# Maxima of two heads on two 64-row tiles, and the scores of one head in a ring of three banks

## The diff under test

The products of parts become seven for the second two heads of a unit (six for the first two), in another order of rows: the first three products lie at rows 0 to 47 for heads 0 and 1, and at rows 64 to 111 for heads 2 and 3. The maxima use only these three (48 rows); each step makes one head of either half, into two neighbouring banks, and one VectorE instruction reduces both banks. The scores use all rows, one head per step, in a ring of three banks; each exp covers one head. The loads are cut by halves and into the leading three parts and the rest.

```diff
-QPART = [0, 0, 1, 1, 0, 2]
-KPART = [0, 1, 0, 1, 2, 0]
+QPART = [0, 0, 1, 1, 0, 2, 1]
+KPART = [0, 1, 0, 1, 2, 0, 2]
+LEADING = 3
+ROWS_OF = [[0, 16, 32, 48, 64, 80], [64, 80, 96, 0, 16, 32, 48]]
+MROW = [96, 112]
...
-            self.maxes = [(qt, 0, TOPK, h, 1) for qt in range(S // P) for h in range(G4)]
-            self.ahead = 7
+            self.maxes = [(qt, 0, TOPK, h, 1) for qt in range(S // P) for h in range(2)]
+            self.ahead = 12
...
-                    per = min(G4, QW // w)
-                    self.maxes += [(qt, k0, w, h, per) for h in range(0, G4, per)]
-            self.ahead = 8
+                    per = min(2, QW // w)
+                    self.maxes += [(qt, k0, w, h, per) for h in range(0, 2, per)]
+            self.ahead = 13
...
-                for k, part in enumerate(([("scores", u, g, 0)], [("scores", u, g, 1)], rest)):
-                    slot = span * u + 3 * g + k
+                for k, part in enumerate([[("scores", u, g, hd)] for hd in range(G4)] + [rest]):
+                    slot = span * u + (G4 + 1) * g + k
                     seq += part + [m for at, m in maxima if slot <= at < slot + 1]
...
-RING, WIDE = (4, 5, 7), (4, 5, 7, 0, 1, 2, 3, 6)
+RING, WIDE = (4, 5, 2, 3), (4, 5, 7, 0, 1, 2, 3, 6)
+PAIRED = ("max", "fmax")
+PARTNER = {4: 5, 2: 3, 0: 1, 6: 7}
+RING2, WIDE2 = (4, 2), (4, 2, 0, 6)
+SCORES = (0, 1, 7)
...
-            def load(layer, u, a):
-
+            def load_parts(layer, u, first, n, signal):
+
+                a = u % 3
                 nk = TOPK if layer == 0 else S
                 for src, dst, sel_, w in ((qd, qs, QPART, S), (kd, ks, KPART, nk)):
-                    for r, part in enumerate(sel_):
-                        rows_ = src[part].rearrange("b (g j r) t -> (b g) r j t", g=G4, j=G4)
-                        sp.dma_start(dst[16 * r:16 * r + 16, a, :, 0:w],
-                                     rows_[u, :, :, 0:w])\
-                          .then_inc(qk_in[layer][a], 16)
-
-            def load_group(u, r):
-
-                for src, dst, sel_ in ((qd, qs, QPART), (kd, ks, KPART)):
-                    rows_ = src[sel_[r]].rearrange("b (g j r) t -> (b g) r j t", g=G4, j=G4)
-                    sp.dma_start(dst[16 * r:16 * r + 16, u, :, :], rows_[u]).then_inc(qk_in[1][u], 16)
+                    for half in range(2):
+                        for r in range(first, min(first + n, len(ROWS_OF[half]))):
+                            rows_ = src[sel_[r]].rearrange("b (g j r) t -> (b g) r j t", g=G4, j=G4)
+                            p0 = ROWS_OF[half][r]
+                            sp.dma_start(dst[p0:p0 + 16, a, 2 * half:2 * half + 2, 0:w],
+                                         rows_[u, :, 2 * half:2 * half + 2, 0:w]).then_inc(signal, 16)
+
+            def load_leading(layer, u):
+                load_parts(layer, u, 0, LEADING, qk_in[layer][u % 3])
+
+            def load_rest(layer, u):
+                load_parts(layer, u, LEADING, 4, mrow_in[layer][u % 3])
+
+            def ones_row(first, n):
+                sp.dma_start(ks[MROW[1]:MROW[1] + 1, first:first + n, 2:4, :],
+                             ks[MROW[0]:MROW[0] + 1, first:first + n, 0:2, :]).then_inc(ones_in, 16)
...
-                load(0, 0, 0)
-                load(0, 1, 1)
+                sp.wait_ge(ones_in, 2)
+                ones_row(0, 3)
+                load_leading(0, 0)
+                load_rest(0, 0)
+                load_leading(0, 1)
...
+                load_rest(layer, 1)
                 for v in range(2, NU):
-                    sp.wait_ge(p_free[layer], steps.plan.ne * (v - 2) + 2)
-                    load(layer, v, v % 3)
+                    if v >= 3:
+                        sp.wait_ge(st_mm[layer], G4 * steps.plan.ne * (v - 2))
+                    load_leading(layer, v)
                     mrow(v - 1)
+                    load_rest(layer, v)
...
-                        o = mbf[:, v % 2, hd:hd + per, qt]
+                        o = mbf[:, v % 2, :, qt]
                     else:
-                        o = mA[:, v % 2, hd:hd + per, qt] if k0 == 0 else mB[:, v % 2, hd:hd + per, qt - 4]
-                    nc.vector.tensor_reduce(o, ps[:, bank, 0:per * w].rearrange("p (j k) -> p j k", j=per),
-                                            AX.X, ALU.max).then_inc(free[bank], 1)
+                        o = mA[:, v % 2, :, qt] if k0 == 0 else mB[:, v % 2, :, qt - 4]
+                    o = o.rearrange("p (b j) -> p b j", b=2)
+                    two = ps[:, bank:bank + 2, 0:per * w]
+                    if per == 1:
+                        o = o[:, :, hd]
+                    else:
+                        two = two.rearrange("p b (j k) -> p b j k", j=per)
+                    nc.vector.tensor_reduce(o, two, AX.X, ALU.max).then_inc(free[bank], 1)
...
-                def probs(u, g, pair):
+                def probs(u, g, hd):
                     qh, c, n, q0, w = plan.exps[g]
-                    k = 2 * g + pair
-                    act.wait_ge(st_mm[layer], 2 * ne * u + k + 1)
-                    if pair == 0:
+                    k = G4 * (ne * u + g) + hd
+                    act.wait_ge(st_mm[layer], k + 1)
+                    if hd == 0:
                         act.wait_ge(p_free[layer], ne * u + g + 1)
-                    nc.scalar.activation(pT[0:n, g % 2, 2 * pair:2 * pair + 2, 0:w],
-                                         ps[0:n, 2 * pair:2 * pair + 2, 0:w], ACT.Exp).then_inc(p_in[layer], 1)
-                    if pair == 1:
+                    nc.scalar.activation(pT[0:n, g % 2, hd, 0:w], ps[0:n, SCORES[k % 3], 0:w], ACT.Exp)\
+                      .then_inc(p_in[layer], 1)
...
-                    _, bank, use = at
-                    if use:
-                        pe.wait_ge(free[bank], use)
-                    return bank
-
-                def scores(u, g, pair):
+                    for b, n in at[3]:
+                        pe.wait_ge(free[b], n)
+                    return at[1]
+
+                def scores(u, g, hd):
 
                     qh, c, n, q0, w = plan.exps[g]
-                    a, k = u % 3, 2 * g + pair
-                    if k == 0:
-                        pe.wait_ge(mrow_in[layer][a], 16 * (u // 3) + 16)
-                    if u or k >= 2:
-                        pe.wait_ge(p_in[layer], 2 * ne * u + k - 1)
-                    for j in range(2):
-                        hd = 2 * pair + j
-                        mm = pe.matmul(ps[0:n, 2 * pair + j, 0:w], ks[0:QROWS + 1, a, hd, c * chunk:c * chunk + n],
-                                       qs[0:QROWS + 1, a, hd, qh * QW + q0:qh * QW + q0 + w],
-                                       start=True, stop=True)
-                    mm.then_inc(st_mm[layer], 1)
+                    a, k = u % 3, G4 * (ne * u + g) + hd
+                    if g == 0 and hd == 0:
+                        pe.wait_ge(mrow_in[layer][a], 256 * (u // 3) + 256)
+                    if k >= 3:
+                        pe.wait_ge(p_in[layer], k - 2)
+                    kr = MROW[hd // 2] + 1
+                    pe.matmul(ps[0:n, SCORES[k % 3], 0:w], ks[0:kr, a, hd, c * chunk:c * chunk + n],
+                              qs[0:kr, a, hd, qh * QW + q0:qh * QW + q0 + w],
+                              start=True, stop=True).then_inc(st_mm[layer], 1)
...
                     for j in range(per):
-                        mm = pe.matmul(ps[:, bank, j * w:(j + 1) * w], qs[0:QROWS, a, hd + j, qt * P:(qt + 1) * P],
-                                       ks[0:QROWS, a, hd + j, k0:k0 + w], start=(j == 0),
-                                       stop=not diagonal, skip_group_check=True)
+                        for i2, b in enumerate((bank, PARTNER[bank])):
+                            at2 = 2 * i2 + hd + j
+                            r = slice(64 * i2, 64 * i2 + 16 * LEADING)
+                            mm = pe.matmul(ps[:, b, j * w:(j + 1) * w], qs[r, a, at2, qt * P:(qt + 1) * P],
+                                           ks[r, a, at2, k0:k0 + w], start=(j == 0),
+                                           stop=not diagonal, skip_group_check=True)
                     if diagonal:
                         for j in range(per):
-                            mm = pe.matmul(ps[:, bank, (j + 1) * w - P:(j + 1) * w], identb[:], causal[:],
-                                           start=False, stop=True, skip_group_check=True)
+                            for b in (bank, PARTNER[bank]):
+                                mm = pe.matmul(ps[:, b, (j + 1) * w - P:(j + 1) * w], identb[:], causal[:],
+                                               start=False, stop=True, skip_group_check=True)
                     mm.then_inc(mx_mm[layer], 1)
```

More of the change, by code:

```diff
@@ L92, in sequence @@
     def sequence(self):
-        span = 3 * self.ne
+        span = (G4 + 1) * self.ne
         maxima = sorted([((v - 1) * span - self.ahead + i * span / self.nm, ("max", v, i))
@@ L205, in __init__ @@
```

(70 more changed lines are left out.)

## The program it belongs to

```python
# layer 0: the keys are the top 30% of the rows by a learned importance (307 of 1024)
scores = jnp.einsum('bhqd,bhkd->bhqk', Q, K) / math.sqrt(hd)
scores = jnp.where(sparse_mask[:, None, None, :] == 0, -jnp.inf, scores)
attn = jax.nn.softmax(scores, axis=-1)
out = jnp.einsum('bhqk,bhkd->bhqd', attn, V)
...
# layer 1: causal
att = jnp.einsum('bhqd,bhkd->bhqk', q, k) * SCALE
att = jnp.where(causal[None, None], att, -jnp.inf)
att = jax.nn.softmax(att, axis=-1)
y = jnp.einsum('bhqk,bhkd->bhqd', att, v)
```

## The kernel as it stood

| | before |
|---|---|
| median of 3 runs | 1020.32 us (1019.45 to 1020.88) |
| profiled execution | 1016.43 us, span 1014.7 us |
| TensorE busy | 824.3 us (81%) |
| VectorE busy | 666.4 us (66%) |
| ScalarE busy | 505.2 us (50%) |
| GpSimd busy | 375.5 us (37%) |
| maxima on VectorE (line 930) | 135.4 + 103.5 + 53.7 us, 560 instructions |
| exps on ScalarE (line 1333) | 240.8 us, 288 instructions |
| maxima on TensorE (line 1680) | 183.8 us, 640 matmuls |
| scores on TensorE (line 1641) | 154.8 us, 576 matmuls |
| values on TensorE (line 1658) | 135.0 us, 1152 passes |

### Its profile

How to read it: one execution, slowest core, us unless ns; L and a number is a source line. 1 busy time by engine, 2 the same in 40 slices (tenths; PEclk the granted TensorE clock), 3 DMA queues, 4 the chain that set the end, 5 groups by cost and what they waited for, 6 DMA issues and landing times.

```text
span 1014.7 us, 15887 instructions
## 1 busy us (share of the span) xinstructions
PE 824.3 (81%) x5248; PEld 483.8 (48%) x5248; DVE 666.4 (66%) x1615; ACT 505.2 (50%) x793; POOL 375.5 (37%) x437
## 2 busy tenths in 40 slices
PE   2779789999899777974699999999977499998800
PEld 1345233333476554632244444444534388988700
DVE  3895767777347778696988888888454533346523
ACT  2233166676644786351146666666654156665500
POOL 7677300000007545675122221222117773065065
PEclk9989689999979999997789999999979599999955
DMA  5106925232432343137647666685006799799553
GB/s 150 25 32 123 199 54 78 42 56 28 135 108 80 110 131 100 40 124 140 110 63 160 142 138 114 122 159 146 2 1 257 296 298 286 242 302 283 176 165 103
DMA packets 133216, 135.01 MB, mean 133 GB/s; under 512 B 13936, under 2 KB 116624, under 8 KB 131984
## 3 DMA queue, kind: packets, MB, share of 16 engines
q1 hardware_dynamic: 124032, 107.77, 42.5%
q0 software_dynamic: 9104, 26.23, 8.8%
HBM read 74.03 MB, written 65.82 MB: 138 GB/s over the span
## 4 chain that ended last, share of the span: by engine, by line
PE 53%; DVE 12%; POOL 12%; DMA 8%; issue 7%; ACT 4%; SPq 4%; DVEq 0%; POOLq 0%; ACTq 0%
PE ps L1658 10%; PE ps L1680 9%; PE ps L1641 8%; PE ps L1596 6%; PE ps L1607 5%; POOL sorted_x L814 4%; DMA ks<-k_parts 3%; POOL sorted_x L787 3%; POOL oN L870 3%; PE ps L1583 3%; SPq L517 2%; PE ps L1668 2%; PE ps L1714 2%; DVE mA L930 2%; PE ps L1685 1%
## 5 line engine op out<-in xcount | busy, mean ns | idle before, releaser
L1333 ACT ACTIVATE arena<-ps 128x1024 f32<-128x1024 f32 (+5 forms) x288 | 240.8, 881 | 162.3 <-PE ps L1641 161.0
L1680 PE MATMUL ps<-ks,arena 96*128 96x307 bf16 (+4 forms) x640 | 183.8, 337 | 28.8 <-DMA ks<-k_parts 19.3
L1641 PE MATMUL ps<-arena,ks 97*128 97x512 bf16 (+5 forms) x576 | 154.8, 354 | 5.1 <-DMA arena<-mT 4.9
L930 DVE TENSOR_REDUCE mA<-ps 128x1 f32<-128x512 f32 (+3 forms) x216 | 135.4, 666 | 29.1 <-PE ps L1685 20.2
L1658 PE MATMUL ps<-arena 128*32 128x512 f32 (+5 forms) x1152 | 135.0, 541 | 1.6 <-POOL arena L756 0.5
L1680 PEld LDWEIGHTS ps<-ks,arena 96*128 96x128 bf16 x640 | 57.6, 99 | 155.3 <-issue 48.0
L930 DVE TENSOR_REDUCE mbf<-ps 128x1 bf16<-128x307 f32 x256 | 103.5, 472 | 25.3 <-PE ps L1680 24.7
L1263 DVE COPY tail<-wbig 128x512 f32 x128 | 55.6, 435 | 82.4 <-issue 49.2
L870 POOL DMA_INDIRECT oN<-sorted_y,wk_sb x64 | 62.0, 969 | 95.8 <-DMA sorted_y<-tail 67.1
L754 POOL TENSOR_TENSOR post<-eps 128x1 f32<-128x1 f32 x64 | 12.4, 194 | 195.2 <-ACT arena L1333 195.2
L1596 PE MATMUL ps<-tail 128*128 128x128 f32 x512 | 69.7, 280 | 8.5 <-ACT tail L1532 5.0
(11 more groups left out here) (223 smaller groups left out, 1405.4 us busy)
## 6 DMA issues: line engine op xcount, KB each, us to landing
ks<-sorted_x SPq DMA_DIRECT2D x64, 256.0 KB, 3.9
sorted_y<-tail SPq DMA_DIRECT2D x64, 256.0 KB, 3.1
sorted_x<-wk_sb SPq DMA_DIRECT2D x10, 1280.0 KB, 9.1
arena<-q_parts SPq DMA_DIRECT2D x96, 128.0 KB, 5.3
wbig<-in_e_w SPq DMA_DIRECT2D x8, 1024.0 KB
q_parts<-arena SPq DMA_DIRECT2D x16, 384.0 KB, 3.0
ks<-k_parts SPq DMA_DIRECT2D x48, 128.0 KB, 7.6
sorted_x<-wk_sb SPq DMA_DIRECT2D x2, 1792.0 KB, 11.6
```

The lines of the kernel that those rows point to most:

```text
L930: nc.vector.tensor_reduce(o, ps[:, bank, 0:per * w].rearrange("p (j k) -> p j k", j=per), AX.X, ALU.max).then_inc(free[bank], 1)
L1333: nc.scalar.activation(pT[0:n, g % 2, 2 * pair:2 * pair + 2, 0:w], ps[0:n, 2 * pair:2 * pair + 2, 0:w], ACT.Exp).then_inc(p_in[layer], 1)
L1641: mm = pe.matmul(ps[0:n, 2 * pair + j, 0:w], ks[0:QROWS + 1, a, hd, c * chunk:c * chunk + n], qs[0:QROWS + 1, a, hd, qh * QW + q0:qh * QW ...
L1680: mm = pe.matmul(ps[:, bank, j * w:(j + 1) * w], qs[0:QROWS, a, hd + j, qt * P:(qt + 1) * P], ks[0:QROWS, a, hd + j, k0:k0 + w], start=(j ...
```

## Timing with the edit

Run time went up by 4.5%.

The change made the kernel slower: 1066.0 us (median of 4 runs, 1060.0 to 1075.5) against 1020.6 us, a ratio of 1.045 with a 95% interval of 1.037 to 1.053. The profiled execution took 1068.57 us, its span is 1066.8 us, 52.1 us longer than before's. Some executions of a kernel run more than 1.5% longer than its fastest, at a lower mean granted clock: ratios and intervals here leave them out, medians and ranges do not. The mean granted clock of the changed kernel was 0.867 to 0.892 in its four executions; in seven of the kernel before, timed beside the first experiments, it was 0.897 to 0.909.

What follows compares the result with a forecast made beforehand. TensorE was taken to set the pace; row tiles net nothing (about 4 us gained in layer 1, 4 lost in layer 0), about 4 us come earlier, about 6 are lost to the ring: 1022 us, range 1001 to 1037.

Steps and rivals of the forecast that it cites:

- Row tiles gain about what switching to and from them costs: Maxima steps of both attention layers: over seven units layer 1 gains about 4 us, layer 0 loses about 4.
- full prices: Tile-shape switches around maxima pairs: up to 3.6 us per unit in layer 1 and 2.9 in layer 0.
- the 4 and 4: Row-tiled maxima over seven units: about 4 us gained in layer 1, about 4 lost in layer 0.
- discount: Tile-shape switches in both layers: cost a little less where a step touches the values; no size given.
- TensorE keeps its full clock: Steady part of both attention layers: TensorE sets the pace, 24.30 and 24.77 of 25 us busy at full clock.
- The sum: Whole kernel: row-tile gains and switches, earlier start, VectorE saving and ring loss, together giving 1022 us.
- Two-bank steps only save VectorE time: Maxima steps: VectorE saves a fixed share per pair, counted with the load saving as about 4 us in all.
- The earlier start: First maxima: half the loads stand ahead of them; with VectorE's saving, about 4 us earlier in all.
- The ring of three costs about 6 us in the last units: Last units, without maxima: twice as many exps, and the fourth score waits for the first exp; about 6 us lost.

Runs made afterwards that it cites:

- the first experiments: Six follow-up kernels, each undoing, adding or moving parts of the change, run four times each beside the kernel before; medians 1038.1 to 1096.8 us.

## Review

### Why the prediction was wrong

It said 1022 us, within 1001 to 1037, and slower as the likeliest; 1066 us lies far outside. The main cause of the measured outcome is the clock: TensorE ran layer 0 at half clock for 56 us after its first scores, before for 4 us, and with 20 matmuls put ahead of the first scores, so that they start at full clock, layer 0 took 135.2 us instead of 157.0 (132.9 before the change). That is 21.7 of the 52.1 us between the two profiled executions. The next part, 12.7 us, is waits in layer 1.

- **Row tiles gain about what switching to and from them costs: right in layer 1, closely, and in part by luck.** It estimated 0.09 us in and 0.09 us out, and some 4 us gained over seven units of layer 1. The trace after shows 0.11 and 0.10 us, and a unit takes 31.6 us with row tiles and 32.1 us with the same two-bank steps on the full array: 0.57 us, 4.0 us over seven. (Its full prices, 3.6 and 2.9 us a unit, would leave 1.4 us gained in layer 1 and 6.3 lost in layer 0; the 4 and 4 rest on a discount that it did not work out.) The Trainium skill, TensorEngine Tiling (Array Packing), Key Properties, says that a change of the tiling mode drains the engine. The trace agrees, with some 0.2 us a step. The loss of 4 us in layer 0 could not be read off by itself; at full clock layer 0 was 2.4 us longer than before, with everything else of the change in it.
- **TensorE keeps its full clock: the step that failed.** The sum took its durations from stretches at full clock and held the clock to be the same after. But both layers begin at half clock, behind their first maxima, and the order of work then has to raise it. The kernel before did so in 4 us, the changed one in 56 us, and with row tiles and some stores moved ahead of loads in 40 us. With pauses put ahead of six units, and the start counted, full clock was not reached in four of seven units with row tiles; without them it was reached in all fourteen, once only after 31 us. So long stretches came more often with row tiles, on few units, but they don't need them: a kernel without row tiles was at half clock for 44 us. What decides a single rise stays open.
- **Two-bank steps only save VectorE time: wrong by sign.** The sum had a small gain on VectorE and no wait for banks. With the ring of three alone, maxima in single banks, a unit of layer 1 took 30.2 us; with two-bank maxima 32.1 us, on the same loads and the full array. TensorE's work is 29.4 us of a unit before and after, and it waits 2 us more: a step that holds two banks needs both free, also from a turn that used one of them, and the row of maxima waits for longer reductions. The first maxima of layer 1, up to their row, took 40.7 us instead of 32.5 as well; on the loads of before it was 43.9 us with two-bank maxima and 31.9 with single banks, in part at a lower clock. VectorE did get shorter instructions per head (1221 ns for 2 x 512 against 2 x 685), but TensorE is what sets the pace.
- **The earlier start: wrong by sign in layer 0, right ahead of layer 1.** Half the bytes ahead of the first maxima were to give, with VectorE's saving, about 4 us; the first row of maxima of layer 0 came 5.6 us later. The queue took about 0.46 us for each of six transfers in a row, with 64 KB apiece as with 128 KB, and 38 instead of 24 stand ahead of stores that the start waits for. With those stores moved ahead of 26 of the loads, the first maxima began at 104.7 us instead of 113.3, so the queue did delay them; nothing was gained, since maxima of the next unit then waited 15.3 us for their loads. Ahead of the first maxima of layer 1, TensorE waited 5.4 us for loads instead of 13.6, and the slower two-bank maxima took that gain back.
- **The ring of three costs about 6 us in the last units: right in kind, the size about right.** With the ring alone, 6.1 us more passed after the last row of maxima of layer 1 (305.6 against 299.5 us), and 1.9 us between the layers; what was not in the sum is 0.5 us for every unit of layer 1 as well, in which TensorE was busy for 30.0 us instead of 29.4. The ring alone took 1038.1 us, 2.1% more than before (1.1 to 3.1%), of which its drops of the clock in layer 0 are a part.

### What to carry to other kernels

Where an engine's clock is granted, a sum of durations holds only if the new order of work reaches full clock as soon as the old one: look at the granted clock at the head of every stage, and count matmuls per window, as the busy share shows 100% at half clock too. A pair of row tiles gains one matmul and pays a switch in and out, which at the prices measured here (0.43 us for the pair and its switches, 0.43 for two in a row) leaves nothing for a pair that stands alone. Merging two instructions of an engine that doesn't set the pace can cost the one that does, since it ties their buffers together; and splitting a transfer in two doubled its place in the queue here though it halved the bytes, so it helps only those who wait for the first half.

### What was not expected of the hardware

- At half clock TensorE was shown busy for 5.00 of 5 us, window after window, and stayed there for 56 us (row tiles); without row tiles it once stayed for 44 us, with short waits, while the same kind of work elsewhere mostly came to full clock in 3 to 20 us. In the kernel before, the first maxima of layer 0 (full array, single banks) were shown busy for 4.7 to 5.0 of every 5 us from 110 to 125 us, at half clock throughout, though with only 14 matmuls in 5 us.
- A wait of TensorE of 1.4 us (for a load) was followed within 2 us by a drop to half clock, in the kernel with two-bank maxima on the full array; with the ring of three alone waits of 1.5 and 1.9 us were followed by one, and a wait of 1.6 us was not.
- Twenty matmuls ahead of the critical work, in a wait that was there anyway, took 21.7 us off a layer, more than any net term of the sum that was predicted.
